# GpSimd's product of h in a quantised feed-forward: whole, or in two halves with a signal each

## Chip, cores and metric

The kernel runs on one core of a Trainium2 chip. The metric is the device time of one execution in microseconds. TensorE (PE) multiplies and transposes, VectorE (DVE) and ScalarE (ACT) do elementwise work and reductions, GpSimd (POOL) does elementwise work on SBUF, SyncE (SP) issues DMAs. Each engine works through its own list in order, and semaphores join the lists.

## What is computed

A macaron block on x of 16 batches, 256 rows, 128 channels, all float32: half a feed-forward, attention, half a feed-forward. The feed-forward quantises its inputs and weights in blocks of 16 to an FP4 grid.

```python
def fp4_quant_dequant(x):                      # blocks of 16 along the last axis
    scale = jnp.maximum(jnp.max(jnp.abs(xb), axis=-1, keepdims=True) / 6.0, 1e-12)
    idx = jnp.searchsorted(_MID, jnp.abs(xb / scale))
    return _GRID[idx] * jnp.sign(xb / scale) * scale
def fp4_linear(x, w):
    return jnp.einsum('bsk,nk->bsn', fp4_quant_dequant(x), fp4_quant_dequant(w))
h = jax.nn.silu(fp4_linear(x, w_gate)) * fp4_linear(x, w_up)     # 352 wide
ffn = fp4_linear(h, w_down)
x = x + 0.5 * ffn(layernorm(x)); x = x + attn(layernorm(x)); x = x + 0.5 * ffn(layernorm(x))
```

Attention is causal with 16 heads of 8 channels.

## The kernel before

A batch has 256 rows; they lie on the 128 partitions as two row tiles, j = 0 and 1. So h is a tile of 128 x 704, the two row tiles side by side (352 = I columns each), and x is 128 x 256.

The feed-forward is a software pipeline (class Pipeline). In each turn every engine walks the same list of step names, FFN_ORDER (line 61), and does its own part of each step. FFN_LAG (from line 52) says how many turns a step lags: in turn `it` a step works on batch `it - lag`. The first pass is woven at its end with the start of attention (the lists WARM, FIRST_SCORES, FIRST_PROBS, FIRST_VALUES, with the prefix `f.`), and the second pass starts woven with attention's end. The second pass (FFN2_ORDER) has no steps lnS and lnV, as its norm is made ready by attention.

For batch b, with its names in the profile, the steps are:

- lnS, lnV, lnN: sums and squares on ACT (f_unused), then GpSimd's fln_mean_neg, fln_var_eps, fln_rstd and fln_shift, then ACT's fln_out. In a turn GpSimd has lnV before lnS.
- quantising x and h: on DVE, block maxima (amax), scale, inverse, normed, odd, exps (step hq does it for the x of batch b + 2 and the h of batch b together); then ACT makes magic from exps (step hq); then DVE makes sum and grid (step hr, line 900 and 903), again for x and h.
- xr and hr on GpSimd: the products grid x scale, called xq_out and hq_out (function rescale, line 555).
- xT, gu0, gu1: TensorE transposes xq_out, ACT copies it to f_xT, TensorE does gate (line 1168) and up (line 1169) for each row tile, ACT takes silu of gate.
- h0, h1: DVE multiplies silu by up, into f_h. The up operand is in PSUM.
- hT0, hT1: TensorE transposes a row tile of hq_out, ACT copies it to f_hT. dn0, dn1: TensorE's down product.

GpSimd does hr two turns before hT (lags 4 and 6). xr has lag 2 and xT lag 3: the product of x made in one turn is transposed at the start of the next. hq_out, hq_grid and hq_scale have two slots. DVE may write a new scale only when the product of two batches before is done:

```python
return (hquant, s, b + base, f_h[:, :, :].rearrange("p j i -> p (j i)"),
        (hquant.ready, b + base - 1) if base or not first(b, 2) else None)
```

The very last batch (function halved) already has its quantising and its product in halves, with semaphores of its own (last_step, last_ready).

## Time and profile before

| | |
|---|---|
| median of 3 runs | 494.47 us (493.34 to 497.21) |
| the profiled execution | 496.8 us, its span 495.1 us |
| mean granted TensorE clock | 0.952 of full speed |
| PE / DVE / ACT / POOL busy | 81% / 87% / 64% / 53% of the span |

The profile comes from one execution. Roughly, the first feed-forward fills the time up to 105 us, up to some 145 us its turns are shared with attention's preparation, attention fills the middle, and the second feed-forward has turns of its own from 400 us on. A row of the timeline has the start, the length, the engine, the line, the operation with output<-input, the shapes, and in brackets the idle time of the engine before it with what ended it. The length of an instruction includes time in which it is held up after it was issued, so "busy" isn't all work. A turn is the time from one xq_out to the next.

### The profile page before, as it was taken

Reading aid. Unit: us, or ns where it says so; the run is one execution under the profiler, and the core shown is the slowest. Engines: PE = TensorE matmul, PEld = TensorE weight load, DVE = VectorE, ACT = ScalarE, POOL = GpSimd, SP = SyncE. Lnnn points to the kernel's source line nnn. Section 1 sums busy time; section 2 is a strip of 40 time slices with the busy share of each in tenths; the row PEclk is TensorE's granted clock in tenths of the full one; section 3 lists DMA queues with packets and bytes.
Section 4 is the critical chain, followed back from the end, with each engine's and each line's share of the span. In section 5 each row is a group of like instructions: output and inputs, shape, how many; then the busy total and the mean of one; then the engine's idle time right before and its main releaser. Section 6 shows DMA issues by size and latency. Waiting matters only on the chain.

```text
span 495.1 us, 12393 instructions
## 1 busy us (share of the span) xinstructions
PE 399.1 (81%) x3433; PEld 290.8 (59%) x3433; DVE 429.0 (87%) x1132; ACT 316.0 (64%) x856; POOL 264.4 (53%) x484
## 2 busy tenths in 40 slices
PE   0557877887788799998999999988896788877786
PEld 0334656655565577776776777666553466656665
DVE  3797999999978958988889889888868989999995
ACT  3557778867532657777777777766673366556643
POOL 6463665756651646776767777655570422333321
PEclk9978999988996899999999999999899699999999
DMA  7986000001445333454444545550000000000001
GB/s 224 234 140 101 1 1 0 1 1 46 138 140 142 99 95 103 136 146 123 130 141 137 142 142 142 144 143 4 4 1 1 1 13 22 21 21 21 21 12 42
DMA packets 38440, 39.30 MB, mean 79 GB/s; under 512 B 1789, under 2 KB 35453, under 8 KB 36093
## 3 DMA queue, kind: packets, MB, share of 16 engines
q1 hardware_dynamic: 38397, 38.79, 30.0%
q8 instruction: 20, 0.33, 0.3%
q14 instruction: 23, 0.19, 0.1%
HBM read 21.91 MB, written 10.49 MB: 65 GB/s over the span
## 4 chain that ended last, share of the span: by engine, by line
PE 38%; issue 23%; DVE 13%; ACT 11%; POOL 7%; DMA 6%; POOLq 1%; ACTq 1%; SPq 0%; DVEq 0%
PE bank L1308 6%; PE bank L1335 5%; DMA q_stack<-nmT 5%; PE bank L1168 5%; PE bank L1169 4%; PE bank L1277 3%; PE bank L1197 3%; ACT probs L799 3%; POOL hq_out L555 3%; PE bank L1254 2%; DVE nm L1059 2%; PE bank L1365 2%; PE bank L1339 2%; POOL xq_out L555 1%; PE bank L1155 1%
## 5 line engine op out<-in xcount | busy, mean ns | idle before, releaser
L799 ACT ACTIVATE probs<-bank 128x512 f32<-128x512 f32 x192 | 111.3, 605 | 49.3 <-PE bank L1308 48.1
L1059 DVE TENSOR_REDUCE nm<-bank 128x2 f32<-128x512 f32 (+1 forms) x192 | 126.0, 679 | 11.1 <-PE bank L1277 10.8
L626 POOL TENSOR_SCALAR_AFFINE_SELECT probs<-probs 128x256 f32<-128x256 f32 (+1 forms) x192 | 90.7, 489 | 71.9 <-ACT probs L799 70.4
L1308 PE MATMUL bank<-q_stack,k_stack 75*128 75x256 bf16 (+1 forms) x512 | 74.8, 250 | 9.5 <-ACT probs L799 5.8
L1277 PE MATMUL bank<-k_stack,q_stack 127*128 127x256 bf16 (+1 forms) x512 | 76.1, 252 | 3.4 <-DVE nm L1059 3.3
L555 POOL TENSOR_TENSOR xq_out<-xq_grid,xq_scale 128x256 f32<-128x256 bf16 x32 | 24.5, 765 | 88.9 <-DVE xq_grid L903 88.9
L1168 PE MATMUL bank<-wguT,f_xT 128*128 128x352 f32 x128 | 58.6, 544 | 6.6 <-ACT f_xT L720 4.6
L727 ACT ACTIVATE f_silu<-bank 128x352 f32<-128x352 f32 x64 | 29.7, 464 | 50.1 <-PE bank L1169 49.0
L1197 PE MATMUL bank<-wdT,f_hT 128*128 128x128 f32 (+1 forms) x384 | 55.9, 283 | 1.4 <-ACT f_hT L738 1.4
L1197 PEld LDWEIGHTS bank<-wdT,f_hT 128*128 128x128 f32 (+1 forms) x384 | 52.1, 200 | 6.6 <-issue 0.9
L1169 PE MATMUL bank<-wguT,f_xT 128*128 128x352 f32 x128 | 54.2, 509 | 0.0
L1308 PEld LDWEIGHTS bank<-q_stack,k_stack 75*128 75x128 bf16 x512 | 37.6, 98 | 26.7 <-ACT probs L799 13.5
L555 POOL TENSOR_TENSOR hq_out<-hq_grid,hq_scale 128x704 f32<-128x704 bf16 x31 | 42.9, 1384 | 10.3 <-DVE hq_grid L903 10.3
L1277 PEld LDWEIGHTS bank<-k_stack,q_stack 127*128 127x128 bf16 x512 | 40.9, 100 | 12.1 <-DVE nm L1059 8.0
L1155 PE MATMUL bank<-ident,xq_out 128*128 128x128 f32 x64 | 14.7, 314 | 37.3 <-POOL xq_out L555 26.5
L1335 PE MATMUL bank<-probs,v_stack 128*32 128x256 f32 x512 | 41.1, 393 | 0.7 <-POOL probs L626 0.4
L1024 DVE TENSOR_TENSOR f_h<-f_silu,bank 128x352 f32<-128x352 f32 x64 | 31.3, 513 | 8.6 <-ACT f_silu L727 8.2
L1169 PEld LDWEIGHTS bank<-wguT,f_xT 128*128 128x128 f32 x128 | 27.6, 216 | 16.7 <-issue 5.5
L1168 PEld LDWEIGHTS bank<-wguT,f_xT 128*128 128x128 f32 x128 | 24.0, 213 | 21.2 <-ACT f_xT L720 14.4
L1188 PE MATMUL bank<-ident,hq_out 128*128 128x128 f32 (+1 forms) x192 | 33.5, 285 | 2.8 <-ACT f_hT L738 2.4
L1155 PEld LDWEIGHTS bank<-ident,xq_out 128*128 128x128 f32 x64 | 6.9, 149 | 45.4 <-POOL xq_out L555 28.8
L880 DVE SCALAR_TENSOR_TENSOR hq_normed<-f_h,hq_inv 128x704 f32<-128x704 f32 x31 | 29.5, 953 | 0.1
(150 smaller groups left out, 885.7 us busy)
## 6 DMA issues: line engine op xcount, KB each, us to landing
...
```

What stands on the lines that cost most here:

```text
L555: nc.gpsimd.tensor_tensor(q.out[:, s, :].rearrange("p (n k) -> p n k", k=BLOCK), q.grid[:, s, :].rearrange("p (n k) -> p n k", k=BLOCK), q ...
L626: nc.gpsimd.affine_select(out=v, in_=v, compare_op=ALU.is_ge, fill=0.0, base=0, pattern=[[0, heads], [1, P]], channel_multiplier=-1).then_ ...
L799: nc.scalar.activation(probs[:, c, :], ps[:, :], ACT.Exp, scale=SCALE).then_inc(done, 1)
L1024: nc.vector.tensor_tensor(f_h[:, j, :], f_silu[:, j, :], ps.up[j][:, 0:I], ALU.mult).then_inc(h_ready[j], 1)
L1059: nc.vector.tensor_reduce(nm[:, j, h0:h0 + n], ps[:, :].rearrange("p (h k) -> p h k", h=n), AX_X, ALU.max, negate=True).then_inc(done, 1)
L1168: nc.tensor.matmul(ps.gate[j][:, 0:I], x, wguT[:, 0, :], start=True, stop=True)
L1169: nc.tensor.matmul(ps.up[j][:, 0:I], x, wguT[:, 1, :], start=True, stop=True).then_inc(gu_filled[j], 1)
L1188: last = nc.tensor.transpose(ps.hT[0:k, P * t:P * t + P], hquant.out[:, s, I * j + P * t:I * j + P * t + k], ident[:, :])
L1197: nc.tensor.matmul(out, f_hT[0:k, t, P * j:P * j + P], wdT[0:k, t, :], start=(t == 0), stop=False)
L1277: last = nc.tensor.matmul(ps[:, keys * h:keys * h + keys], q_stack[0:ROWS, s, h0 + h, P * j:P * j + P], k_stack[0:ROWS, s, h0 + h, 0:keys] ...
L1308: last = nc.tensor.matmul(ps[:, w * n:w * n + w], k_stack[0:SROWS, s, HG * g + h, k0:k0 + P], q_stack[0:SROWS, s, HG * g + h, q0:T], start ...
L1335: nc.tensor.matmul(ps[VW * h:VW * h + VW, 0:T], window(s, 0, h), probs[:, slot + h // 2, T * (h % 2):T * (h % 2) + T], start=(half == 0), ...
```

## The change

The whole product hq_out (128 x 704) of a batch, but the last of the second pass, becomes two of 128 x 352. Step hr now makes the first half (row tile 0) and signals h_half_ready. A new step hs with lag 5 makes the second half in the next turn and signals hquant.ready. In FFN_ORDER hs stands after hq and before xr. hs waits until DVE has made exps of the next batch's h (QEXPS of its steps); the last two batches of a pass don't wait for that. TensorE's transposes hT0 wait for h_half_ready, hT1 for hquant.ready. The woven lists get f.hs at the places that the diff shows. No arithmetic changes.

```diff
--- before.py
+++ after.py
@@ -55,10 +55,10 @@
     "xq xr",
     "xT gu0 h0 gu1 h1",
     "hq hr",
-    "",
+    "hs",
     "hT0 hT1 dn0 dn1",
 )) for step in steps.split()}
-FFN_ORDER = "hT0 xT hT1 xq lnV gu0 lnS gu1 dn0 hq xr h0 h1 hr lnN dn1".split()
+FFN_ORDER = "hT0 xT hT1 xq lnV gu0 lnS gu1 dn0 hq hs xr h0 h1 hr lnN dn1".split()
 FFN2_ORDER = [step for step in FFN_ORDER if step not in ("lnS", "lnV")]
 FFN2_LAG = {step: max(0, FFN_LAG[step] - 1) for step in FFN2_ORDER}
 FFN_UNROLL = 2
@@ -97,18 +97,18 @@
 FFN1_END = 13
 FFN_TURN = " ".join(f"f.{step}" for step in FFN_ORDER)
 WARM = """
-third f.hT0 f.xT lnN bias f.hT1 f.xq f.gu0 xT xTc f.lnV f.gu1 qk c1 f.hq f.h0 lnS f.h1 lnA split lnE f.xr f.lnS v f.dn0 f.hr f.lnN
+third f.hT0 f.xT lnN bias f.hT1 f.xq f.gu0 xT xTc f.lnV f.gu1 qk c1 f.hq f.h0 lnS f.h1 lnA split lnE f.hs f.xr f.lnS v f.dn0 f.hr f.lnN
 f.dn1 c2 stack
 """
 FIRST_SCORES = """
-third f.hT0 f.xT lnN bias f.hT1 f.xq f.gu0 xT xTc f.gu1 qk c1 v f.dn0 f.hq f.h0 f.h1 split f.hr f.xr f.dn1 stack S0 S1 S2 c2 S3 lnS S4
+third f.hs f.hT0 f.xT lnN bias f.hT1 f.xq f.gu0 xT xTc f.gu1 qk c1 v f.dn0 f.hq f.h0 f.h1 split f.hr f.xr f.dn1 stack S0 S1 S2 c2 S3 lnS S4
 lnA S5 lnE S6 S7 S8 S9 S10 S11
 """
 FIRST_PROBS = """
-nmS third lnN S0 f.hT0 S1 nm f.hT1 xT xTc S2 f.hq f.dn0 f.dn1 stack qk S3 ST0 c1 S4 f.hr ST1 S5 split ST2 S6 lnS ST3 S7 lnA
+nmS third f.hs lnN S0 f.hT0 S1 nm f.hT1 xT xTc S2 f.hq f.dn0 f.dn1 stack qk S3 ST0 c1 S4 f.hr ST1 S5 split ST2 S6 lnS ST3 S7 lnA
 c2 S8 lnE bias S9 v ST4 S10 S11
 """
-FIRST_VALUES = "nmS ST5 S0 f.hT0 third  ST6 lnN S1 f.hT1 nm  ST7 S2 f.dn0 f.dn1 stack  ST8 S3 xT xTc"
+FIRST_VALUES = "f.hs nmS ST5 S0 f.hT0 third  ST6 lnN S1 f.hT1 nm  ST7 S2 f.dn0 f.dn1 stack  ST8 S3 xT xTc"
 REST_VALUES = """
 f.hT0 bias  ST9 S4 f.hT1  ST10 S5 f.dn0 f.dn1 lnS  ST11 lnA S6 AV0 AV1  ST0 lnE S7 qk  ST1 oc0 c1 S8  ST2 split S9 AV2 AV3
 ST3 c2 oc1 S10 v  ST4 S11
@@ -416,6 +416,7 @@
         wqk_ready, consts, ones_ready, ones_stacked = sem("wqk_ready"), sem("consts"), sem("ones_ready"), sem("ones_stacked")
         mask_q_ready, mask_k_ready, masks_stacked = sem("mask_q_ready"), sem("mask_k_ready"), sem("masks_stacked")
         wT_filled, wT_read = sem("wT_filled"), sem("wT_read")
+        h_half_ready = sem("h_half_ready")
         f_sum_ready, f_squares_ready, f_var_ready = sem("f_sum_ready"), sem("f_squares_ready"), sem("f_var_ready")
         f_xT_filled, f_xT_read = sem("f_xT_filled"), sem("f_xT_read")
         gu_filled = [sem(f"gu{j}_filled") for j in range(NT)]
@@ -556,13 +557,12 @@
                     q.out[:, s, :].rearrange("p (n k) -> p n k", k=BLOCK), q.grid[:, s, :].rearrange("p (n k) -> p n k", k=BLOCK),
                     q.scale[:, s, :].unsqueeze(2).to_broadcast([P, q.blocks, BLOCK]), ALU.mult).then_inc(q.ready, 1)
 
-            def rescale_half(j, s):
-                pool.wait_ge(last_step, HALF_STEPS * (j + 1))
+            def rescale_half(j, s, ready):
                 n = hquant.blocks // NT
                 nc.gpsimd.tensor_tensor(
                     hquant.out[:, s, I * j:I * j + I].rearrange("p (n k) -> p n k", k=BLOCK),
                     hquant.grid[:, s, I * j:I * j + I].rearrange("p (n k) -> p n k", k=BLOCK),
-                    hquant.scale[:, s, n * j:n * j + n].unsqueeze(2).to_broadcast([P, n, BLOCK]), ALU.mult).then_inc(last_ready, 1)
+                    hquant.scale[:, s, n * j:n * j + n].unsqueeze(2).to_broadcast([P, n, BLOCK]), ALU.mult).then_inc(ready, 1)
 
             def ffn(base, ps):
                 def x_mean(b, s, it):
@@ -592,11 +592,20 @@
                         pool.wait_ge(hT_filled[NT - 1], b + base - 1)
                     if halved(base, b):
                         for j in range(NT):
-                            rescale_half(j, s)
+                            pool.wait_ge(last_step, HALF_STEPS * (j + 1))
+                            rescale_half(j, s, last_ready)
                     else:
-                        rescale(hquant, b + base, s)
-
-                steps = {"xr": x_rescale, "hr": h_rescale}
+                        pool.wait_ge(hquant.step, QSTEPS * (b + base + 1))
+                        rescale_half(0, s, h_half_ready)
+
+                def h_rescale_rest(b, s, it):
+                    if halved(base, b):
+                        return
+                    if not (isinstance(b, int) and b >= NB - 2):
+                        pool.wait_ge(hquant.step, QSTEPS * (b + base + 1) + QEXPS)
+                    rescale_half(1, s, hquant.ready)
+
+                steps = {"xr": x_rescale, "hr": h_rescale, "hs": h_rescale_rest}
                 if not base:
                     steps.update({"lnS": x_mean, "lnV": x_inverse_std})
                 return ffn_pipeline(base, steps)
@@ -1177,7 +1186,7 @@
                         if halved(base, b):
                             pe.wait_ge(last_ready, j + 1)
                         else:
-                            pe.wait_ge(hquant.ready, n + 1)
+                            pe.wait_ge((h_half_ready, hquant.ready)[j], n + 1)
 
                         if j:
                             pe.wait_ge(hT_read[0], 2 * (n + 1))
```

Where it stands on the engines. GpSimd's list (POOL), a turn of the first pass just after the loop; L562 is the half product:

```order
L577 TENSOR_SCALAR fln_var_eps<-f_squares 128x2 [waits f_squares_ready]
L581 TENSOR_TENSOR fln_rstd<-fln_var_eps,half_power 128x2 [waits fln_out_ready,f_var_ready]
L583 TENSOR_TENSOR fln_shift<-fln_mean_neg,fln_rstd 128x2 [waits fln_rstd_ready]
L573 TENSOR_SCALAR fln_mean_neg<-f_sum 128x2 [waits fln_shift_ready,f_squares_ready,f_sum_ready]
L555 TENSOR_TENSOR xq_out<-xq_grid,xq_scale 128x256 [waits xq_step,f_xT_filled]
L555 TENSOR_TENSOR hq_out<-hq_grid,hq_scale 128x704 [waits hq_step,hT1_filled]
```

and after the change, where the first product of 128 x 352 is hs (the second half of one batch), between the norm's operations and xq_out, and the last one is hr (the first half of the next batch):

```order
L577 TENSOR_SCALAR fln_var_eps<-f_squares 128x2 [waits f_squares_ready]
L581 TENSOR_TENSOR fln_rstd<-fln_var_eps,half_power 128x2 [waits fln_out_ready,f_var_ready]
L583 TENSOR_TENSOR fln_shift<-fln_mean_neg,fln_rstd 128x2 [waits fln_rstd_ready]
L573 TENSOR_SCALAR fln_mean_neg<-f_sum 128x2 [waits fln_shift_ready,f_squares_ready,f_sum_ready]
L562 TENSOR_TENSOR hq_out<-hq_grid,hq_scale 128x352 [waits hq_step]
L556 TENSOR_TENSOR xq_out<-xq_grid,xq_scale 128x256 [waits xq_step,f_xT_filled]
L562 TENSOR_TENSOR hq_out<-hq_grid,hq_scale 128x352 [waits hq_step,hT1_filled]
```

The whole product behind xq_out has become a half; another half has come in ahead of xq_out, behind fln_mean_neg.

GpSimd's list in the first turn that is shared with attention (WARM), where aln_ names are the norm of attention; before:

```order
L541 TENSOR_TENSOR aln_mean_neg<-aln_mv,minus_one 128x2 [waits aln_step]
L547 TENSOR_TENSOR aln_rstd<-aln_var_eps,half_power 128x2
L550 TENSOR_TENSOR aln_shift<-aln_mean_neg,aln_rstd 128x2 [waits aln_mean_neg_ready,aln_rstd_ready]
L555 TENSOR_TENSOR xq_out<-xq_grid,xq_scale 128x256 [waits xq_step,f_xT_filled]
L573 TENSOR_SCALAR fln_mean_neg<-f_sum 128x2 [waits fln_shift_ready,f_squares_ready,f_sum_ready]
L555 TENSOR_TENSOR hq_out<-hq_grid,hq_scale 128x704 [waits hq_step,hT1_filled]
L616 TENSOR_TENSOR x_all<-x_all,bias 128x256 [waits aln_out_ready]
```

and after:

```order
L542 TENSOR_TENSOR aln_mean_neg<-aln_mv,minus_one 128x2 [waits aln_step]
L548 TENSOR_TENSOR aln_rstd<-aln_var_eps,half_power 128x2
L551 TENSOR_TENSOR aln_shift<-aln_mean_neg,aln_rstd 128x2 [waits aln_mean_neg_ready,aln_rstd_ready]
L562 TENSOR_TENSOR hq_out<-hq_grid,hq_scale 128x352 [waits hq_step]
L556 TENSOR_TENSOR xq_out<-xq_grid,xq_scale 128x256 [waits xq_step,f_xT_filled]
L573 TENSOR_SCALAR fln_mean_neg<-f_sum 128x2 [waits fln_shift_ready,f_squares_ready,f_sum_ready]
L562 TENSOR_TENSOR hq_out<-hq_grid,hq_scale 128x352 [waits hq_step,hT1_filled]
L625 TENSOR_TENSOR x_all<-x_all,bias 128x256 [waits aln_out_ready]
```

Here the new half stands between aln_shift and xq_out.

TensorE's list at the start of a turn, before (the transposes of h's row tile 0, of x, and the first of row tile 1):

```order
L1188 MATMUL bank<-ident,hq_out 128x128 [waits hT1_read,hq_ready]
L1188 MATMUL bank<-ident,hq_out 128x128
L1188 MATMUL bank<-ident,hq_out 96x128
L1155 MATMUL bank<-ident,xq_out 128x128 [waits f_xT_read,xq_ready]
L1155 MATMUL bank<-ident,xq_out 128x128
L1188 MATMUL bank<-ident,hq_out 128x128 [waits hT0_read,hq_ready]
```

and after:

```order
L1197 MATMUL bank<-ident,hq_out 128x128 [waits hT1_read,h_half_ready]
L1197 MATMUL bank<-ident,hq_out 128x128
L1197 MATMUL bank<-ident,hq_out 96x128
L1164 MATMUL bank<-ident,xq_out 128x128 [waits f_xT_read,xq_ready]
L1164 MATMUL bank<-ident,xq_out 128x128
L1197 MATMUL bank<-ident,hq_out 128x128 [waits hT0_read,hq_ready]
```

Nothing is moved on TensorE; the first transposes wait for another signal. DVE's and ACT's lists are the same as before.

## Rows read from the trace of the kernel before

**Rows 1.** Stretch, length, busy us of PE, PEld, DVE, ACT, POOL; granted clock; DMA.
```profile
56.00:97.00 41.00, 33.05 (x192) 24.97 (x192) 40.72 (x110) 33.60 (x122) 26.00 (x36) 1.00 0.00 0
...
400.00:475.00 75.00, 60.69 (x353) 45.77 (x352) 74.48 (x201) 46.28 (x134) 23.95 (x23) 1.00 0.07 19
```

**Rows 2.** Timeline of one turn, start us, length us, engine, line, operation.
```profile
62.59 0.28 DVE L903 TENSOR_TENSOR xq_grid<-xq_sum,xq_magic 128x256 bf16<-128x256 bf16 x1
...
62.95 0.83 POOL L555 TENSOR_TENSOR xq_out<-xq_grid,xq_scale 128x256 f32<-128x256 bf16 x1 [0.99 <-DVE xq_grid L903]
...
63.59 0.88 DVE L869 TENSOR_REDUCE hq_amax<-f_h 128x44 f32<-128x704 f32 x1
...
63.74 1.38 POOL L555 TENSOR_TENSOR hq_out<-hq_grid,hq_scale 128x704 f32<-128x704 bf16 x1
...
64.39 0.77 DVE L874 TENSOR_SCALAR xq_scale<-xq_amax 128x16 f32<-128x16 f32 x1
...
64.88 0.86 PE L1168 MATMUL bank<-wguT,f_xT 128*128 128x352 f32 x2 [0.21 <-ACT f_xT L720]
...
66.76 0.75 PE L1169 MATMUL bank<-wguT,f_xT 128*128 128x352 f32 x2
...
67.55 0.46 ACT L727 ACTIVATE f_silu<-bank 128x352 f32<-128x352 f32 x1
...
68.22 0.78 ACT L674 ACTIVATE hq_magic<-hq_exps 128x704 bf16<-128x704 bf16 x1
...
68.61 0.28 DVE L900 TENSOR_TENSOR xq_sum<-xq_odd,xq_magic 128x256 bf16<-128x256 bf16 x1
...
69.03 0.52 DVE L900 TENSOR_TENSOR hq_sum<-hq_odd,hq_magic 128x704 bf16<-128x704 bf16 x1
...
69.47 0.28 DVE L903 TENSOR_TENSOR xq_grid<-xq_sum,xq_magic 128x256 bf16<-128x256 bf16 x1
```

**Rows 3.** The instructions that write xq_scale: ns, shortest, median, longest.
```profile
L874 DVE TENSOR_SCALAR xq_scale<-xq_amax x32: 165/811/1277, 9.1 to 469.5; 128x16 f32<-128x16 f32 x32
```

**Rows 4.** Timeline, the two sums in a later turn that waits for neither.
```profile
134.03 0.27 DVE L900 TENSOR_TENSOR xq_sum<-xq_odd,xq_magic 128x256 bf16<-128x256 bf16 x1
134.23 0.51 DVE L900 TENSOR_TENSOR hq_sum<-hq_odd,hq_magic 128x704 bf16<-128x704 bf16 x1
```

**Rows 5.** Timeline of a turn in the second pass.
```profile
446.20 0.78 ACT L674 ACTIVATE hq_magic<-hq_exps 128x704 bf16<-128x704 bf16 x1
...
447.01 0.53 DVE L900 TENSOR_TENSOR hq_sum<-hq_odd,hq_magic 128x704 bf16<-128x704 bf16 x1
```

**Rows 6.** GpSimd's half products, which only the last batch has.
```profile
L562 POOL TENSOR_TENSOR hq_out<-hq_grid,hq_scale x2: 786/786/787, 486.1 to 489.5; 128x352 f32<-128x352 bf16 x2
```

**Rows 7.** Groups of instructions by line, TensorE's transposes of h: busy, mean ns | idle before.
```profile
L1188 PE MATMUL bank<-ident,hq_out 128*128 128x128 f32 (+1 forms) x192 | 33.5, 285 | 2.8 <-ACT f_hT L738 2.4 <-POOL hq_out L562 0.4
```

**Rows 8.** Timeline, GpSimd alone, the norm's operations in the turn of rows 2.
```profile
66.22 0.63 POOL L577 TENSOR_SCALAR fln_var_eps<-f_squares 128x2 f32<-128x2 f32 x1 [1.10 <-ACT f_unused L703]
...
68.48 0.22 POOL L573 TENSOR_SCALAR fln_mean_neg<-f_sum 128x2 f32<-128x2 f32 x1 [0.20 <-POOL fln_shift L583]
```

**Rows 9.** Timeline, GpSimd's bias addition beside a DVE operation.
```profile
107.26 0.73 POOL L616 TENSOR_TENSOR x_all<-x_all,bias 128x256 f32<-128x256 f32 x1 [0.22 <-ACT aln_out L668]
...
107.56 0.71 DVE L880 SCALAR_TENSOR_TENSOR xq_normed<-fln_out,xq_inv 128x256 f32<-128x256 f32 x1
```

**Rows 10.** Timeline, product and transposes of x in a turn shared with attention.
```profile
104.88 0.62 POOL L555 TENSOR_TENSOR xq_out<-xq_grid,xq_scale 128x256 f32<-128x256 bf16 x1
...
105.56 0.44 PE L1155 MATMUL bank<-ident,xq_out 128*128 128x128 f32 x2 [2.06 <-POOL xq_out L555]
```

**Rows 11.** Timeline, DVE's scale for the last batch beside GpSimd's product.
```profile
481.91 1.39 POOL L555 TENSOR_TENSOR hq_out<-hq_grid,hq_scale 128x704 f32<-128x704 bf16 x1 [4.83 <-DVE hq_grid L903]
482.23 1.10 DVE L951 TENSOR_SCALAR hq_scale<-hq_amax 128x22 f32<-128x22 f32 x1
```

## Prediction

> **What bounds the kernel now.** I read first the busy time of two stretches that hold nothing but feed-forward turns, the middle of the first pass and that of the second [rows 1]. In both the clock is granted in full (1.00, the 2.4 GHz level), DVE is busy 99% of the time and GpSimd 63% and 32%. That makes DVE the suspect, and the change helps DVE. So the timeline of one turn of the first pass comes next [rows 2], to see who really waits for whom.
>
> The DVE side of that turn holds a stall. GpSimd's product for h (hq_out) runs from 63.74 for 1.38, to 65.12. DVE's two maxima end at 63.59 + 0.88 = 64.47, and the tiny xq_scale that follows is recorded from 64.39 to 65.16, which is right after GpSimd lets go. Over the 32 of them xq_scale takes 811 ns in the median and 165 ns at best [rows 3]. So DVE loses about 0.6 us in such a turn to GpSimd's product.
>
> But the same rows hold a second loop through the turn, and it does not contain that stall. From one xq_grid to the next: xq_grid ends at 62.87; GpSimd's xq_out runs to 63.78; transposes and copy of x follow, and the gate matmul starts at 64.88, released by the copy; the last up matmul ends at 66.76 + 0.75 = 67.51; ScalarE's second silu starts at 67.55; xq_magic and hq_magic follow it and hq_magic ends at 68.22 + 0.78 = 69.00; DVE's hq_sum starts at 69.03; xq_grid ends at 69.75. Round trip 6.88 us, with no step that waits for anything outside the loop. The telling number is the 0.03 between hq_magic's end and hq_sum's start. From xq_sum to hq_sum it is 0.42 here (68.61 to 69.03), where a later turn that has no such wait shows 0.20 [rows 4]: so DVE stands between the two sums, for ScalarE, and the view just doesn't print a gap so short. In the second pass it is the same: hq_magic ends at 446.98, hq_sum starts at 447.01 [rows 5]. The "99% busy" of DVE is in part a tiny instruction that is recorded as long while it is held up. Two loops of nearly equal length lie on top of each other, and the one through GpSimd, TensorE and ScalarE ends last.
>
> **The change, part by part.**
>
> 1. The first half in place of the whole. A half took 786 ns [rows 6], so after xq_out (which ends at 63.78) GpSimd is free at 63.74 + 0.79 = 64.53, where DVE is ready at 64.47. xq_scale then ends near 64.60 in place of 65.16: DVE is about 0.57 earlier through maxima, exponents and the first product of silu. On the path it is worth 0, since silu, magic and hq_sum hang on TensorE and ScalarE; the second product of h can't start before the second silu ends (67.55 + 0.46 = 68.01), and hq_sum can't before 69.00. The cover that hides the stall today is that ScalarE chain. In the second pass, where GpSimd has nothing but these products (23 of them in 75 us [rows 1], so nearly 11 turns of 6.8 us), I put the turns at 0 each for that reason.
>
> 2. The transposes' own signal. TensorE's wait for h products ahead of its transposes is 0.4 us in the whole kernel [rows 7]: both halves are done the turn before their transposes. Worth 0.
>
> 3. The second half in the first pass. It is issued behind the norm's small operations, and the last of these, fln_mean_neg, ends at 68.48 + 0.22 = 68.70 [rows 8]. If nothing there gets earlier, the half runs from about 68.75 to 69.54. If all of DVE's 0.57 is passed on (fln_var_eps is held while hq_normed runs), it is 68.20 to 69.00. What it meets there is not the products of gate and up, but DVE's two sums. That GpSimd with a product of two SBUF operands holds up such a DVE operation is seen in a later turn: the addition of the bias holds GpSimd from 107.26 to 107.99, and DVE's xq_normed, recorded as 0.71, ends 0.28 after it [rows 9]. To be harmless the port must be free by 68.83, so that xq_sum and its 0.20 fit ahead of 69.03. Early end: 69.00 - 68.83 = +0.17. Late end: 69.54 - 68.83 = +0.71, or +0.51 if xq_sum has slipped through before. Bound from below: 0, if two bf16 operands aren't held up, as the bias case had f32. I take +0.25, near the early end, since the waits of GpSimd's chain are on DVE's port operations, which move earlier. It counts in the turns of 6.9 us between 56 us, where the clock has come up for good [rows 1], and the first shared one at 104.88 [rows 10], which are 7: **+1.75**.
>
> The Trainium skill (SBUF — State Buffer, Who interferes with whom) says that a DVE instruction with two SBUF inputs contends with a GpSimd instruction that reads SBUF, and that one with a single SBUF input does not. By it the half is free beside f_h (one operand in PSUM) and not beside the sums, and the bias rows agree [rows 9]; no row of before shows the bf16 sums against a GpSimd product.
>
> 4. The second half in the turns shared with attention's preparation. Here GpSimd's list has the half directly before xq_out. At 104.88 xq_out starts late, behind aln_shift, and TensorE has idled 2.06 for it when its transposes start at 105.56 [rows 10]; the two turns after that have the same shape. So 0.79 goes straight onto TensorE's wait, less what DVE, 0.57 earlier, gives to GpSimd's small operations ahead of it: +0.22 per turn, bounds -0.57 (DVE's gain sets the turn) and +0.79 (it helps nothing). Three turns: **+0.66**. In the fourth, TensorE still works on the down product when x is ready: 0. In the two turns after that the half waits for the next batch's exponents with only the bias addition and later work behind it: 0.
>
> 5. Behind the scores and in the second pass: the halves cost 0.19 more GpSimd time per batch (2 x 0.786 - 1.38) in idle time: 0.
>
> 6. The end. DVE's hq_scale for the last batch is recorded as 1.10 while the whole product of the batch before runs [rows 11]. With halves DVE gets in between them, and is held again one operation later: of 0.6 some **-0.2** stays.
>
> Sum: 1.75 + 0.66 - 0.2 = +2.2 us. The profiled execution took 496.8 us, so it would take 499.0; its span of 495.1 lies 1.7 below that. It is 2.3 above the median of the three runs, 494.47, on which I put the forecast: **496.7 us**.
>
> **The rivals.** *The stall is the bound* (faster). If hq_sum waits for DVE's own past and not for ScalarE, each of the turns gains up to what xq_scale loses: 32 x (688 - 165) ns = 16.7 us at most by [rows 3], of which perhaps half remains after the costs above: 486 us. For it: DVE at 99%. Against it: the 0.03 us in both passes. It decides where the gap from hq_magic's end to hq_sum's start is over 0.1 before the change, and it isn't. 12%.
>
> *The second half lands between the two sums* (slower). If fln_mean_neg stays at 68.70, the half takes hold about 68.78 when xq_sum is done, and hq_sum, due at 69.03, waits until about 69.57: +0.54 on the loop in 7 turns, 3.8, and with the full 0.79 in three shared turns 2.4: +6.0 with the -0.2, 500.5 us. It decides where the half starts after 68.5. For it: fln_var_eps waits first of all for ScalarE's squares, which do not move, so that only its holding up by DVE can be saved. 20%.
>
> *Nothing moves* (same). The half ends before the second silu's product does, or bf16 sums aren't held up, and DVE's gain pays for the shared turns: -0.2, 494.3 us. 30%.
>
> *The forecast*, a small loss: 38%.
>
> **How the numbers follow.** A change of about 1% (4.9 us) is what a measurement of this kernel can tell. The forecast and the third rival are within that: 0.68. The first rival is faster: 0.12. The second is slower: 0.20. The bounds of the unknown costs give 0 - 1.7 - 0.2 = -1.9 below and 7 x 0.71 + 3 x 0.79 - 0.2 = +7.1 above, 492.6 and 501.6. The range runs from 491, a little into the first rival, to 501, which takes in the second.
>
> **What would show it.** Right: xq_scale falls to about 0.2 in feed-forward turns; the turns of the second pass stay near 6.8 us with DVE now idle for about half a microsecond ahead of the sums or the second f_h, on ScalarE; in the first pass xq_sum is recorded longer than 0.28 and the turn is 7.0 to 7.2; xq_out of the shared turns is later by some tenths. Wrong: turns of the second pass below 6.5 us would show that the stall was on the path. TensorE's clock can upset the sum either way, as it was granted less in the shared turns, and I have given that no term.

## The result, and the profile after

| | before | changed |
|---|---|---|
| median | 496.83 us (491.45 to 501.52, 20 runs) | 497.99 us (493.1 to 504.62, 20 runs) |
| span of the profiled execution | 495.1 us | 495.8 us |
| mean granted TensorE clock | 0.952 | 0.955 |

The ratio is 1.0056, with a 95% interval of 1.0032 to 1.0080. Ratios, here and below, leave disturbed executions out, so they need not be the quotient of the medians. By it the change costs about half a per cent (2.8 us); the medians themselves lie 1.2 us apart. Either is inside the 1% that had been called "same". The forecast was +2.2 us, and 496.7 us for the changed kernel.

Two stretches that hold only feed-forward turns, of the kernel after, in the columns of [rows 1]:

```profile
57.00:98.00 41.00, 33.06 (x192) 24.97 (x192) 39.40 (x110) 33.49 (x122) 23.59 (x43) 1.00 0.00 1
401.00:476.00 75.00, 60.84 (x355) 45.78 (x352) 69.62 (x201) 46.24 (x134) 25.91 (x33) 1.00 0.07 19
```

DVE's busy time fell from 40.72 to 39.40 us and from 74.48 to 69.62 us; the count of its instructions did not change, nor did the length of the turns in them. What went is time in which DVE was held up. The answer to [rows 3] and [rows 6], of the kernel after (instructions by tile: shortest, median, longest, in ns):

```profile
L883 DVE TENSOR_SCALAR xq_scale<-xq_amax x32: 164/210/545, 9.2 to 470.7; 128x16 f32<-128x16 f32 x32
L562 POOL TENSOR_TENSOR hq_out<-hq_grid,hq_scale x64: 777/783/787, 33.1 to 490.3; 128x352 f32<-128x352 bf16 x64
```

xq_scale fell from 811 to 210 ns, so DVE has its stall back, as forecast. A turn, from one xq_out to the next, is nevertheless what it was: in the second pass 6.75 and 6.82 us by turns in both kernels, over ten turns on end. In the first pass the turns were 6.74 and 6.89 us before and are 6.76 and 6.89 after. The timeline of such a first-pass turn, of the kernel after, to be laid beside [rows 2]:

```profile
68.61 0.22 POOL L573 TENSOR_SCALAR fln_mean_neg<-f_sum 128x2 f32<-128x2 f32 x1 [0.20 <-POOL fln_shift L583]
...
68.78 0.78 POOL L562 TENSOR_TENSOR hq_out<-hq_grid,hq_scale 128x352 f32<-128x352 bf16 x1
68.83 0.78 ACT L683 ACTIVATE hq_magic<-hq_exps 128x704 bf16<-128x704 bf16 x1
...
69.09 0.62 DVE L909 TENSOR_TENSOR xq_sum<-xq_odd,xq_magic 128x256 bf16<-128x256 bf16 x1
...
69.64 0.53 DVE L909 TENSOR_TENSOR hq_sum<-hq_odd,hq_magic 128x704 bf16<-128x704 bf16 x1
```

xq_sum is held up by the half product (0.62 in place of 0.28), and yet hq_sum starts 0.03 behind hq_magic's end (69.61), just as before. The half ends at 69.56, 0.05 us before hq_magic does.

In the second pass DVE now waits for ScalarE in the open (second pass, kernel after):

```profile
440.36 0.52 DVE L1033 TENSOR_TENSOR f_h<-f_silu,bank 128x352 f32<-128x352 f32 x1 [0.24 <-ACT f_silu L736]
440.53 0.78 ACT L683 ACTIVATE hq_magic<-hq_exps 128x704 bf16<-128x704 bf16 x1
441.34 0.53 DVE L909 TENSOR_TENSOR hq_sum<-hq_odd,hq_magic 128x704 bf16<-128x704 bf16 x1 [0.26 <-ACT hq_magic L683]
```

What the change costs has to be looked for elsewhere. In the turns shared with attention's preparation, the half stands between aln_shift and xq_out, and TensorE waits 2.20 us where it waited 2.06 [rows 10]:

```profile
104.92 0.78 POOL L562 TENSOR_TENSOR hq_out<-hq_grid,hq_scale 128x352 f32<-128x352 bf16 x1
105.67 0.62 POOL L556 TENSOR_TENSOR xq_out<-xq_grid,xq_scale 128x256 f32<-128x256 bf16 x1
106.34 0.44 PE L1164 MATMUL bank<-ident,xq_out 128*128 128x128 f32 x2 [2.20 <-POOL xq_out L556]
```

The four shared turns were 7.84, 9.93, 10.85 and 10.65 us; after, 7.99, 10.67, 10.58 and 10.80: +0.77 us. The sum of the four repeats well for the changed kernel: two more kernels below with the same first pass or the same shared turns (experiment 2 on the changed kernel, and experiment 4's with the half later in the value stage) have 40.03 and 40.00 against 40.04. It repeats less well for the kernel before: experiment 2 on it leaves the first pass alone and shows 38.43 against 39.27, with two stretches at 1.2 GHz where this trace has three. So the loss in these turns is 0.8 to 1.6 us.

A second place that looks like a loss is the first value stage, which the prediction did not look at. There the list begins with f.hs. Timeline of the kernel before:

```profile
171.22 0.28 DVE L1070 TENSOR_TENSOR nm_rest<-nm,nm_parts 128x32 f32<-128x32 f32 x1
...
172.12 1.10 DVE L1074 TENSOR_TENSOR nm_parts<-nm_rest,nm_parts 128x32 bf16<-128x32 f32 x1
...
173.37 0.27 PE L1287 MATMUL bank<-ident_bf,nm_parts 128*48 128x128 bf16 x2 [0.86 <-DVE nm_parts L1074]
```

and of the kernel after:

```profile
172.21 0.79 POOL L562 TENSOR_TENSOR hq_out<-hq_grid,hq_scale 128x352 f32<-128x352 bf16 x1
172.31 0.73 DVE L1079 TENSOR_TENSOR nm_rest<-nm,nm_parts 128x32 f32<-128x32 f32 x1
...
173.65 1.10 DVE L1083 TENSOR_TENSOR nm_parts<-nm_rest,nm_parts 128x32 bf16<-128x32 f32 x1
...
174.89 0.27 PE L1296 MATMUL bank<-ident_bf,nm_parts 128*48 128x128 bf16 x2 [2.28 <-DVE nm_parts L1083]
```

In this execution nm_rest, beside the half, takes 0.45 us more, the chain behind it is late, and TensorE waits 2.28 us in place of 0.86. ScalarE's copy of these transposes (nmT) of that batch comes 0.86 us later against the kernel before than the one of the previous batch did. Behind it TensorE works at half clock: the down product's six matmuls from 176.88 take 1.49 us, where before they took 0.83 (from 174.97). By the next nmT that is another 1.6 us.

But this loss does not follow the half from trace to trace. Experiment 2's kernel on the changed one has the same first pass; there nm_rest starts ahead of the half and isn't held:

```profile
170.13 0.28 DVE L1083 TENSOR_TENSOR nm_rest<-nm,nm_parts 128x32 f32<-128x32 f32 x1
170.34 0.78 POOL L562 TENSOR_TENSOR hq_out<-hq_grid,hq_scale 128x352 f32<-128x352 bf16 x1
...
171.89 0.27 PE L1300 MATMUL bank<-ident_bf,nm_parts 128*48 128x128 bf16 x2 [0.48 <-DVE nm_parts L1087]
```

And in experiment 4's first kernel, which has no half at this place, nm_rest is as long as 0.56 us beside GpSimd's work on probs, and TensorE waits nearly as long as above:

```profile
168.03 1.00 POOL L637 TENSOR_SCALAR_AFFINE_SELECT probs<-probs 128x256 f32<-128x256 f32 x2
168.52 0.56 DVE L1081 TENSOR_TENSOR nm_rest<-nm,nm_parts 128x32 f32<-128x32 f32 x1
...
170.70 0.27 PE L1298 MATMUL bank<-ident_bf,nm_parts 128*48 128x128 bf16 x2 [1.88 <-DVE nm_parts L1085]
```

From the first nmT to the third it takes 34.62 us in the kernel before, 36.05 in the second trace of the same first pass; 37.07 in the changed kernel, 34.28 in the second trace of its first pass. The longer step of 19.2 us from the second nmT to the third, in place of 17.6, stands also in three traces without a half at the head of this stage. So what the half costs here is not shown, and may be nothing.

How much later the kernel after is than the kernel before, at points of the program in the two profiled executions: 0.64 us at the last unshared x product (97.68 to 97.04; nearly all of it arises in the first 50 us, and two kernels whose first pass is the same but for a signal, in experiments 3 and 4 below, differ there by 0.93, so it says nothing of the change), 1.41 behind the shared turns, 0.67 at the first nmT (156.69), 1.53 at the second, 3.12 at the third, 3.84 at the last (355.68), 1.16 from 400 us on, 0.7 at the end. Between 355 and 400 us the kernel before had one stretch at 1.2 GHz more. Two single executions can't settle the size of the loss. The second traces of the same two first passes help a little: from the twelfth x product to the last nmT it takes 258.6 and 259.1 us with the whole product, 261.8 and 262.2 with the change. That is 3 us more both times, of which the shared turns account for 0.8 to 1.6; whether the rest is the change's, and where in attention it arises, is open.

### The profile page after: what moved, and what is told of

It is laid out like the page before. It is cut to its first block, busy times and chain, and to the rows that moved or that the text cites. A ratio compares the mean times of both kernels' runs of the same rounds, so it can differ in the third digit from the quotient of the medians.

```text
span 495.8 us, 12432 instructions
## 1 busy us (share of the span) xinstructions
PE 398.2 (80%) x3433; PEld 290.7 (59%) x3433; DVE 417.9 (84%) x1132; ACT 315.8 (64%) x856; POOL 264.2 (53%) x515
## 4 chain that ended last, share of the span: by engine, by line
PE 42%; issue 23%; ACT 12%; DVE 10%; POOL 8%; DMA 4%; ACTq 1%; POOLq 1%; SPq 0%; DVEq 0%
PE bank L1317 6%; PE bank L1344 6%; PE bank L1177 5%; PE bank L1178 4%; PE bank L1206 4%; PE bank L1286 4%; DMA q_stack<-nmT 3%; ACT probs L808 3%; PE bank L1263 3%; DVE nm L1068 3%; PE bank L1348 2%; POOL hq_out L562 2%; PE bank L1374 2%; POOL xq_out L556 2%; PE bank L1164 2%
## 5 line engine op out<-in xcount | busy, mean ns | idle before, releaser
L562 POOL TENSOR_TENSOR hq_out<-hq_grid,hq_scale 128x352 f32<-128x352 bf16 x64 | 50.0, 782 | 51.3 <-DVE hq_exps L898 39.8
L1177 PE MATMUL bank<-wguT,f_xT 128*128 128x352 f32 x128 | 57.3, 533 | 6.5 <-ACT f_xT L729 4.5
L1206 PE MATMUL bank<-wdT,f_hT 128*128 128x128 f32 (+1 forms) x384 | 57.0, 287 | 1.4 <-ACT f_hT L747 1.4
L1206 PEld LDWEIGHTS bank<-wdT,f_hT 128*128 128x128 f32 (+1 forms) x384 | 53.1, 203 | 6.6 <-ACT x_all L721 0.9
L1317 PEld LDWEIGHTS bank<-q_stack,k_stack 75*128 75x128 bf16 x512 | 37.5, 98 | 27.4 <-ACT probs L808 13.0
L1178 PE MATMUL bank<-wguT,f_xT 128*128 128x352 f32 x128 | 53.5, 502 | 0.0
L1033 DVE TENSOR_TENSOR f_h<-f_silu,bank 128x352 f32<-128x352 f32 x64 | 32.9, 517 | 15.0 <-ACT f_silu L736 14.3
L1178 PEld LDWEIGHTS bank<-wguT,f_xT 128*128 128x128 f32 x128 | 26.9, 210 | 16.1 <-issue 4.5
L1177 PEld LDWEIGHTS bank<-wguT,f_xT 128*128 128x128 f32 x128 | 23.7, 211 | 21.0 <-ACT f_xT L729 14.4
L889 DVE SCALAR_TENSOR_TENSOR hq_normed<-f_h,hq_inv 128x704 f32<-128x704 f32 x31 | 28.3, 912 | 0.1
```

What stands on the lines that cost most here:

```text
L562: nc.gpsimd.tensor_tensor(hquant.out[:, s, I * j:I * j + I].rearrange("p (n k) -> p n k", k=BLOCK), hquant.grid[:, s, I * j:I * j + I].rea ...
L1033: nc.vector.tensor_tensor(f_h[:, j, :], f_silu[:, j, :], ps.up[j][:, 0:I], ALU.mult).then_inc(h_ready[j], 1)
L1177: nc.tensor.matmul(ps.gate[j][:, 0:I], x, wguT[:, 0, :], start=True, stop=True)
L1178: nc.tensor.matmul(ps.up[j][:, 0:I], x, wguT[:, 1, :], start=True, stop=True).then_inc(gu_filled[j], 1)
L1206: nc.tensor.matmul(out, f_hT[0:k, t, P * j:P * j + P], wdT[0:k, t, :], start=(t == 0), stop=False)
L1317: last = nc.tensor.matmul(ps[:, w * n:w * n + w], k_stack[0:SROWS, s, HG * g + h, k0:k0 + P], q_stack[0:SROWS, s, HG * g + h, q0:T], start ...
```

## The experiments

Each was timed against the kernel before on the same chip, whose median there was 496.0 to 497.5 us. A ratio below 1 is faster than before. The four shared turns run from the twelfth to the sixteenth x product: 39.27 us before, 40.04 after.

**1. Is DVE's stall worth anything?** The kernel before, with its product of h cut to 16 of 704 columns from the third batch on (the rest of hq_out is left as it was, so the output differs):

```diff
-                        rescale(hquant, b + base, s)
+                        nc.gpsimd.tensor_tensor(hquant.out[:, s, 0:BLOCK], hquant.grid[:, s, 0:BLOCK],
+                            hquant.scale[:, s, 0:1].to_broadcast([P, BLOCK]), ALU.mult).then_inc(hquant.ready, 1)
```

> The kernel before, with GpSimd's product of h cut from 704 to 16 columns from the third batch on (the rest of hq_out is left as it was, so the output is not the reference's). This takes away the whole of GpSimd's hold on DVE there, more than the change can. Theory 'a second loop through GpSimd, TensorE and ScalarE ends last': xq_scale falls to about 0.17 to 0.25 us in feed-forward turns, and the turns stay at 6.75 to 6.9 us in both passes, DVE waiting for ScalarE instead; only the shared turns gain, 1 to 3 us in all, ratio to before 0.993 to 0.999. Theory 'the stall is the bound': turns of 6.2 to 6.3 us, 24 of them, ratio about 0.975.

Measured: 491.41 us, ratio 0.9909 (0.9876 to 0.9941). The unshared turns are 6.74 to 6.89 us as ever, with the product all but gone and xq_scale at 164 ns. Timeline of the second pass, this run:

```profile
436.74 0.78 ACT L678 ACTIVATE hq_magic<-hq_exps 128x704 bf16<-128x704 bf16 x1
437.01 0.28 DVE L904 TENSOR_TENSOR xq_sum<-xq_odd,xq_magic 128x256 bf16<-128x256 bf16 x1
...
437.55 0.52 DVE L904 TENSOR_TENSOR hq_sum<-hq_odd,hq_magic 128x704 bf16<-128x704 bf16 x1 [0.26 <-ACT hq_magic L678]
```

That settles the unshared turns: the stall is worth nothing there. But the four shared turns fell from 39.27 (38.43 in the other trace) to 34.88 us, 3.6 to 4.4 us where 1 to 3 had been expected, and with them the ratio lies below the expected 0.993. There GpSimd's product is on the path, which accounts for most of the 0.9%.

**2. Take ScalarE's step out of the second pass.** In the second pass DVE makes hq_magic itself, behind hq_exps; once on the kernel before, once on the changed one:

```diff
-                        magic(hquant, b + base)
+                        if not base:
+                            magic(hquant, b + base)
@@ quantise_both
+                        if base:
+                            dve.wait_ge(hquant.step, QSTEPS * (b + base) + QEXPS)
+                            nc.vector.tensor_scalar(hquant.magic[:, :], hquant.exps[:, :], MAGIC_MUL, MAGIC_ADD, ALU.mult, ALU.add).then_inc(hquant.magic_ready, 1)
```

> The kernel before; in the second pass DVE makes hq_magic (0.33 us) right behind hq_exps, in place of ScalarE (0.78). The loop through ScalarE gets about 0.35 us shorter, DVE's own gets 0.25 to 0.33 longer. Theory 'two loops of nearly equal length': DVE's own loop, with the stall in it, is now the longer one: turns of the second pass 7.0 to 7.1 us in place of 6.78, ratio 1.005 to 1.008. Were the stall hidden by something else than a nearly full DVE, the turns would get shorter here.

> The same edit in the kernel after. Theory: the stall is gone, so DVE has the room, and the loop through ScalarE, which held the change's gain back, is shorter: turns of the second pass 6.4 to 6.55 us, 11 of them, so about 3 us less than the kernel after, ratio to before 0.998 to 1.001. If something else bounds the turn (TensorE's or GpSimd's part), it stays at 6.75 to 6.82 and the ratio at 1.005.

Measured: on the kernel before 502.86 us, ratio 1.0161 (1.0108 to 1.0215), turns 7.04 and 7.13 us; on the changed one 497.27 us, ratio 1.0011 (0.9972 to 1.0049), turns 6.54 and 6.64 us. The first ratio is a miss: 1.005 to 1.008 had been expected. Turns longer by 0.3 us account for 3 us of the 8; two more, of 7.39 and 8.16 us, lie at a stretch at 1.2 GHz from 416 to 420 us that no other trace has there; the rest is open. The turns themselves came as expected, or just above. So four turns can be laid side by side: with ScalarE's step in the loop, 6.75 and 6.82 whether the product is whole or moved in halves; with the step taken out, 7.04/7.13 whole and 6.54/6.64 in halves. The stall is worth 0.5 us a turn, stands in DVE's own row of work, and ScalarE's row hides it in both kernels. The instructions around it, first with the whole product (second pass, kernel before with hq_magic on DVE):

```profile
436.86 1.38 POOL L555 TENSOR_TENSOR hq_out<-hq_grid,hq_scale 128x704 f32<-128x704 bf16 x1
...
437.46 0.81 DVE L875 TENSOR_SCALAR xq_scale<-xq_amax 128x16 f32<-128x16 f32 x1
```

then moved in halves (second pass, the kernel of experiment 5, which has the same second pass as this one):

```profile
435.69 0.78 POOL L562 TENSOR_TENSOR hq_out<-hq_grid,hq_scale 128x352 f32<-128x352 bf16 x1
...
436.41 0.17 DVE L886 TENSOR_SCALAR xq_scale<-xq_amax 128x16 f32<-128x16 f32 x1
```

**3. The halves without the move.** Both halves stand back to back where the whole product stood, with their own signals; in one kernel in both passes, in the other in the first pass alone (the diff is the second's; in the first, both conditions are always true):

```diff
                         rescale_half(0, s, h_half_ready)
+                        if not base:
+                            rescale_half(1, s, hquant.ready)
@@ h_rescale_rest
-                    if halved(base, b):
+                    if halved(base, b) or not base:
                         return
```

> The change without its move: both halves are made in step hr, one behind the other, each with its own signal for its transposes. If the separate signals were worth anything, this shows it; TensorE never waits for them in the trace, so 0. GpSimd is busy 0.19 us longer in a turn and DVE's xq_scale slips in between the halves, so hq_scale or the next operation is held instead. Turns stay at 6.75 to 6.9. Ratio 0.998 to 1.002. If the loss of the change came from the split itself (more GpSimd time), it would show here: 1.004 or more.

> The changed kernel, with the second half moved to its later place in the second feed-forward pass alone; in the first pass both halves stand back to back where the whole product stood (their own signals stay). Theory (the move costs at the shared stages: +0.8 us in the four turns beside the first attention work, +0.9 us at the start of the value stage where POOL's half holds DVE's nm_rest, and nothing in the second pass, whose turns are set by DVE): the losses are gone, ratio to the kernel before 0.993 to 0.999, as for both halves in place everywhere, and the second pass's turns stay at 6.75 and 6.82 us. Rival (what the change loses comes from the second pass or from no place at all): 1.003 to 1.008, as the changed kernel.

Measured: 495.3 us, ratio 0.9946 (0.9897 to 0.9996), and 493.89 us, ratio 0.9941 (0.9900 to 0.9981). They can't be told from each other. The second is faster than the kernel before; for the first alone that is thin, as its interval all but reaches 1 and its median is only 0.7 us below that of the kernel before (495.3 to 496.04). Together with experiment 4's first kernel (0.9934) the gain of about 0.6% stands; 0.998 to 1.002 had been expected. The second kernel differs from the changed one in the first pass alone, and 0.9941 lies well apart from 1.0056: the move costs in the first pass. In the second pass nothing is seen of it. The shared turns are 37.46 and 37.48 us, 0.95 to 1.8 less than in the two traces of the whole product. Of all seven traces with the halves back to back in these turns, none is above 37.67.

**4. What in the halves brings it, and which places of the move cost.** The halves in place in the first pass, but TensorE waits for both:

```diff
-                            pe.wait_ge((h_half_ready, hquant.ready)[j], n + 1)
+                            pe.wait_ge((h_half_ready, hquant.ready)[j if base else 1], n + 1)
```

> The halves stand back to back in the first pass (moved in the second pass alone, as in the run before that gave a ratio of 0.994), but in the first pass PE waits for both halves before it transposes the first. Theory A (the gain of 0.6% comes from the own signal: PE starts the first half's transposition some 0.6 us earlier in the shared turns, and ACT, PE and DVE behind it): back to the kernel before, 0.999 to 1.002, shared turns from the 12th to the 16th x product at 39 us. Theory B (it comes from DVE getting in between two short products where one long one held it): stays at 0.992 to 0.997, shared turns at 37.5 us.

Measured: 494.43 us, ratio 0.9934 (0.9893 to 0.9976); shared turns 7.42, 9.20, 10.43 and 10.40 us, within 0.01 of those with two signals. The own signal is worth nothing. GpSimd's time can't be what is saved either, since two halves take 1.55 us and the whole 1.38. What is left, and what the rows show, is that DVE gets in between two short instructions of GpSimd. First shared turn of the kernel before:

```profile
97.76 1.38 POOL L555 TENSOR_TENSOR hq_out<-hq_grid,hq_scale 128x704 f32<-128x704 bf16 x1
...
98.36 0.81 DVE L874 TENSOR_SCALAR xq_scale<-xq_amax 128x16 f32<-128x16 f32 x1
```

and with the halves back to back (the view adds the two halves up, 1.55 us together):

```profile
98.07 1.55 POOL L562 TENSOR_TENSOR hq_out<-hq_grid,hq_scale 128x352 f32<-128x352 bf16 x2
...
98.67 0.21 DVE L885 TENSOR_SCALAR xq_scale<-xq_amax 128x16 f32<-128x16 f32 x1
```

xq_scale is through at 98.88, long before the second half is, at 99.62. In a shared turn xq_out hangs on GpSimd's small operations for attention's norm, these on DVE's statistics, and these stand behind hq_exps and f_h on DVE. There the stall is on the path, and 0.42 us of it come back in the first of these turns (7.84 to 7.42, the same in every trace of either kind). It isn't the full 0.6: the x normalising that comes next is held by the second half instead, 0.53 us in place of 0.36 in experiment 3's first kernel.

Behind the shared turns the two traces differ by another 1.6 us up to the first nmT, and here the clock plays in. TensorE's down product at the end of the last shared turn, before:

```profile
135.07 1.49 PE L1197 MATMUL bank<-wdT,f_hT 128*128 128x128 f32 x6
```

and in this run:

```profile
133.11 0.83 PE L1208 MATMUL bank<-wdT,f_hT 128*128 128x128 f32 x6
```

Between 97 and 147 us the kernel before has three stretches of some 3.4 us at 1.2 GHz (granted 0.66 in 106 to 111 and in 117 to 122 us, 0.57 in 134 to 138), each in a turn in which TensorE had stood for 1.5 to 3.1 us for xq_out or qk_rest. This run has one, at 114 to 118 us, and the third, which fell on the down product, is not there. That is no plain effect of the halves: this run also has waits as long without such a stretch (2.88 us at 132.6), the second trace of the whole product (experiment 2) has two stretches and none on the down product, and the kernel of experiment 5 with halves in place has two as well. With the same first pass as before, but two stretches in place of three and a shorter one behind them (7 us in place of 10, near 151), it is 57.95 us from the twelfth x product to the first nmT in place of 59.65: 1.7 us that no line of the program accounts for. With the halves in place it is 56.1 to 57.6 us.

Then the changed kernel with the half put later: in both places that had shown a loss, and in the value stage alone.

```diff
-third f.hT0 f.xT lnN bias f.hT1 f.xq f.gu0 xT xTc f.lnV f.gu1 qk c1 f.hq f.h0 lnS f.h1 lnA split lnE f.hs f.xr f.lnS v f.dn0 f.hr f.lnN
+third f.hT0 f.xT lnN bias f.hT1 f.xq f.gu0 xT xTc f.lnV f.gu1 qk c1 f.hq f.h0 lnS f.h1 lnA split lnE f.xr f.hs f.lnS v f.dn0 f.hr f.lnN
...
-FIRST_VALUES = "f.hs nmS ST5 S0 f.hT0 third  ST6 lnN S1 f.hT1 nm  ST7 S2 f.dn0 f.dn1 stack  ST8 S3 xT xTc"
+FIRST_VALUES = "nmS ST5 S0 f.hT0 third  ST6 f.hs lnN S1 f.hT1 nm  ST7 S2 f.dn0 f.dn1 stack  ST8 S3 xT xTc"
```

> The changed kernel with the second half put later in two orders: behind x's product in the four shared turns (not ahead of it), and behind the query and key parts at the start of the value stage (not ahead of the stage's first step). Theory: each of the two places has its own price, 0.8 us for the shared turns and 0.9 us (up to 2.4 us where PE then falls into a stretch at half clock) for the value stage, so about 1.7 us less than the changed kernel: 0.999 to 1.003 of the kernel before; the wait for nm_parts at the value stage's first step back from 2.3 to about 0.9 us. Rival (place doesn't matter, the change loses elsewhere): 1.004 to 1.008.

> The changed kernel with the second half put later in the order of the first value stage alone, behind the query and key parts. Theory: PE's wait for nm_parts falls from 2.3 to about 0.9 us and with it 0.9 us, more where the clock falls with it: 1.001 to 1.005 of the kernel before, between the changed kernel and the one with both places late. Rival (the wait is hidden by what follows on PE): as the changed kernel, 1.0045 to 1.007.

Measured: 493.95 us, ratio 0.9980 (0.9943 to 1.0016), and 497.13 us, ratio 1.0035 (0.9996 to 1.0073). The first interval lies below that of the changed kernel (1.0032 to 1.0080), the second overlaps with it. In the second kernel, the half now behind the chain:

```profile
169.93 0.28 DVE L1079 TENSOR_TENSOR nm_rest<-nm,nm_parts 128x32 f32<-128x32 f32 x1
...
172.07 0.27 PE L1296 MATMUL bank<-ident_bf,nm_parts 128*48 128x128 bf16 x2 [0.86 <-DVE nm_parts L1083]
172.21 0.78 POOL L562 TENSOR_TENSOR hq_out<-hq_grid,hq_scale 128x352 f32<-128x352 bf16 x1
```

From the first nmT to the second it took 16.98 us before, 17.84 in the changed kernel and 16.96 here; from the second to the third 17.64, 19.23 and 17.64. But experiment 2's kernel on the changed one, with the half still at the head of the stage, has 16.75 and 17.53. So these traces do not show that the place in the value stage matters, and the ratios don't either. The place in the shared turns does matter: the two kernels here differ in that alone, and the four turns take 37.63 us in place of 40.00. The stretches at half clock there are two instead of three, so this 2.4 us may be more than the place alone is worth.

**5. Put together what helped.** Experiment 3's second kernel with hq_magic on DVE in the second pass:

> The halves moved in the second pass alone, as in its neighbour, and in that pass DVE makes hq_magic itself behind hq_exps, so that ACT's copy no longer stands between DVE's two steps and ACT's f_silu starts earlier. Theory (in the second pass the turn is DVE's row of work, f_h waiting for ACT, so taking ACT's step out shortens a turn by 0.2 us once POOL's product is split): ten turns at 6.5 to 6.65 us, 1.8 to 2.2 us less than with the halves moved in the second pass alone, ratio 0.989 to 0.995: faster than both kernels. Rival (the gain of the shorter turns is taken back behind it, at the last batch's stages): 0.993 to 0.999, as its neighbour.

Measured: 492.66 us, ratio 0.9928 (0.9891 to 0.9965). Ten turns of the second pass take 66.02 us, where the same ten take 67.85 without the step moved: 1.8 us less. In 61 us of such turns, from 401 us on, DVE is now busy for 60.2 and TensorE for 50.4 (in the changed kernel, from 401 to 462 us, 56.6 and 49.5):

```profile
401.00:462.00 61.00, 50.42 (x296) 38.03 (x294) 60.16 (x177) 34.27 (x103) 23.41 (x28) 1.00 0.07 20
```

Does the clock matter by itself? Experiment 3's second kernel, and in the shared turns TensorE makes five idle transpositions of the identity before it waits for x's product (overwritten by the real ones):

```diff
+                    fill = not base and isinstance(b, int) and b >= 11
+                    if fill:
+                        pe.wait_ge(f_xT_read, n)
+                        for _ in range(5):
+                            nc.tensor.transpose(ps.xT[:, 0:P], ident[:, :], ident[:, :])
                     pe.wait_ge(xquant.ready, n + 1)
-                    if base or not first(b, 1):
+                    if (base or not first(b, 1)) and not fill:
```

> As the kernel with the halves moved in the second pass alone, and in the shared turns PE makes five idle transpositions of the identity (0.27 us each at 2.4 GHz, overwritten behind) before it waits for x's product; the output is the reference's. Theory A (part of what a wait of PE costs there comes back through its clock: the stretches at 1.2 GHz between 97 and 157 us, 3 of 3.4 us in the kernel before and 1 with the halves in place, follow turns in which PE stood): no such stretch between 97 and 157 us, 1 to 1.5 us off for each one avoided, ratio 0.989 to 0.993. Theory B (the clock goes its own way, and the idle transpositions only take time of the path): 0.994 to 0.999.

Measured: 492.78 us, ratio 0.9921 (0.9883 to 0.9959). Granted clock in the same stretch, first with one signal (experiment 4), then here:

```profile
114.00:118.00 4.00, 3.36 (x9) 2.22 (x10) 4.00 (x9) 1.56 (x5) 3.92 (x7) 0.57 0.00 0
```

```profile
114.00:118.00 4.00, 3.47 (x14) 2.12 (x13) 4.00 (x6) 3.25 (x13) 3.92 (x4) 1.00 0.00 0
```

The last stretch at half clock between 97 and 146 us is gone (the one behind it, from 146 to 156 us, is not, though the expectation had reckoned it in), and the turns are 7.42, 9.21, 10.44 and 10.41 us, unchanged. At that spot DVE and GpSimd are busy for 4.00 and 3.92 of the 4 us, and a slow TensorE costs nothing. So a stretch at 1.2 GHz has no price of its own: this one cost none, where the down product of the last shared turn took 1.49 us in place of 0.83. Whether the idle work brings anything as a whole (0.9921 against 0.9941 and 0.9934) the intervals don't tell.

The same idea for the unshared turns of both passes, the half moved there and hq_magic on DVE, everything else in place:

```diff
-                        if base:
+                        if base or not isinstance(b, int):
@@ h_rescale
-                        if not base:
+                        if not base and isinstance(b, int) and b not in (2, 8):
```

> The second half is moved in the looped turns of both passes and stands behind the first in the shared and the peeled turns; in the looped turns of both passes DVE makes hq_magic itself. Theory (ACT's row from hq_magic to f_silu sets the looped turn in both passes, as it did in the second): looped turns of the first pass go from 6.75/6.89 to 6.55 to 6.7 us, six of them, so about 1 us less than with ACT's step taken out in the second pass alone, ratio 0.987 to 0.993. Rival (in the first pass DVE is held 0.35 us a turn by the half beside xq_sum and is the bound itself once it has one step more): first-pass turns at 6.85 to 7.1 us, ratio 0.993 to 0.998.

Measured: 494.23 us, ratio 0.9948 (0.9912 to 0.9983). The second pass has its short turns (6.44 and 6.64), the first pass none: 6.76, 6.77, 7.38, 8.09, 7.11, 6.76. The expected gain of 1 us did not come. Two of the three long turns lie at a stretch of half clock (72 to 77 us) that no other run has there; the first ends before it, and in that one DVE stands idle for 0.47 us ahead of xq_amax, for what the view doesn't tell. In the turns of 6.76 DVE shows no gap, and xq_sum is still held by the half (0.61 us in the turn to 62.96), so DVE may be the bound there, as the rival had it, if with a shorter turn than it said. That wasn't tested.

Last, all that helped in one kernel: halves in place in the first pass, the second half moved and hq_magic on DVE in the second pass, the filled wait.

> All that helped, in one kernel: in the first pass both halves back to back where the whole product stood, in the second pass the second half moved and hq_magic made by DVE behind hq_exps, and five idle transpositions before PE waits for x's product in the shared turns. Theory (the shares add up: 0.6% from the halves in the shared turns, 1.8 us from the second pass's turns at 6.44 to 6.65 us): 0.987 to 0.992. If the filled wait brings nothing of its own, as its trace suggests (its shared turns are as long as without it), the ratio stays at that of the same kernel without it, 0.993, and the shared turns at 37.5 us. Rival (the second pass's gain is lost again between 340 and 400 us, where the last attention stages and the clock differ from run to run): 0.994 to 0.997.

Measured: 491.00 us against 497.49, ratio 0.9881 (0.9832 to 0.9930). The shared turns are 37.45 us, the second pass's 6.54 and 6.64. This version beats both kernels. It can't be told from those of 0.9921 and 0.9928, whose parts it joins.

## Why the prediction was right, and where it wasn't

The central claim, that the stall is worth nothing in the unshared turns, was right and for the stated reason. The sum came out near (+2.2 forecast, +2.8 by the ratio, +1.2 by the medians), but that is in good part luck: its largest term was nearly nothing, and a loss in attention, which it put at nothing, seems to stand in its stead. By its own steps:

1. *The first half in place of the whole: DVE 0.57 earlier, worth 0.* Right for the unshared turns, in both passes, and shown from both sides: experiment 1 takes the product away and the turns stay; experiment 2 takes ScalarE's step away and the stall appears in the turn. The 0.03 us from hq_magic's end to hq_sum's start was the row that told it, against "DVE 99% busy". The 0.57 fits too: xq_scale fell by 0.60. In the shared turns the step was booked under 4.
2. *The own signal: 0.* Right (experiment 4, one signal: turns equal to 0.01 us).
3. *The second half collides with DVE's sums: +0.25 in 7 turns, +1.75.* The mechanism was right, the size wrong. xq_sum is held (0.58 to 0.66 in place of 0.28), but a turn grew by 0.02 at most: the seven from 49 to 98 us, 47.66 before, took 47.72. The turns of 7.0 to 7.2 us that were to show it did not come. The term was 0.06 for all seven, where even the early end had 0.17 for each. (The seven that the forecast counted, from 56.21 to 104.88, are six of this kind and the first shared one, which step 4 counts again; the six took 40.83, and 40.89 after.) The step that failed is "the port must be free by 0.20 ahead of hq_sum". xq_sum ran while it was held, and hq_sum started 0.08 behind the half's end. The halves did come at the early end, as the reason given for it said: 68.78 here, 5.23 behind its xq_out at 63.55, is 68.18 on the clock of [rows 2].

   The Trainium skill (SBUF — State Buffer, Who interferes with whom) bears on it: its rule that a DVE instruction with two SBUF inputs contends with a GpSimd one that reads SBUF holds here for bf16 too, by the 0.62 above. The forecast also had from it that a DVE instruction with a single SBUF input does no harm, and left out the section's exception: two-port modes, which tensor_scalar can take. xq_scale is a tensor_scalar with one SBUF input, and was held: 811 ns beside the whole product, 210 beside halves, 164 with the product cut. Whether a two-port mode is why, no run here shows. hq_amax, a reduction, was not held beside the same product (0.87 us), as the section has it.
4. *The shared turns: +0.66.* Measured +0.77 against the trace of before, +1.6 against the other one. By turns it was +0.15, +0.74, -0.27 and +0.15 where the forecast had +0.22 three times and then 0, so the near sum is luck; the fourth turn alone differs by 0.74 us between the two traces of the whole product (10.66 and 9.92). The mechanism was right, as the balance of two effects that experiments 3 and 4 take apart: 0.95 to 1.8 us gained by the halves, some 2.5 us (37.5 to 40.0, with what the clock adds) lost again by putting one of them ahead of xq_out. What was missed is that the gain is to be had without the loss.
5. *Behind the scores and in the second pass: 0.* Right for the second pass (turns of 6.75 and 6.82 in both; experiment 3: 0.9946 and 0.9941). Behind the scores the step counted GpSimd's time and called it idle, and did not ask which DVE operations stand beside the half. In the trace of after 0.9 us of wait and 1.6 us at the lower clock follow the half at the head of FIRST_VALUES; in the other trace of the same first pass neither does. What both traces show is that from the twelfth x product to the last nmT it takes 3 us longer than before, of which 0.8 to 1.6 us lie in the shared turns. So attention, put at 0, seems to cost 1.4 to 2.4 us. Which of its places does, is open, and two traces of each are few: the same stretch takes anything from 257.1 to 261.0 us in the traces with the halves in place.
6. *The end: -0.2.* hq_scale fell from 1.10 [rows 11] to 0.50, and from the last xq_out to the last half product it is 14.18 us in place of 14.59: -0.4.

These terms can't be added up to the measured 1.2 to 2.8 us. The spans of the two profiled executions differ by 0.7 us only; between the shared turns and the first nmT the kernel after won 0.7 back, between 355 and 400 us another 2.7, and the clock differs there from one execution to the other. The prediction gave the clock no term and said so; same first passes that differ by 1.7 us between two traces are what it left out.

Of the rivals, "the stall is the bound" was wrong for the kernel as a whole and right for four turns; the prediction asked for one bound and there were two. "The second half lands between the two sums" fell: the half ends 0.05 before hq_magic does. Its price for that bound, 32 x 688 ns, goes by xq_scale's mean; the rows show the median, 811.
